# A graph layer's edge preparation: first subtraction behind its own gathers, and all engines one prep tile nearer to the tiles

### Which function is being tuned?

```python
# 3125 nodes, 100000 edges sorted by dst, 16 features in and out
w_m = (efeat @ W_msg + b_msg).reshape(E, 16, 16)
w_a = (efeat @ W_attn + b_attn).reshape(E, 16, 16)
h_src = feat[src][:, :, None]
e1, e2 = w_m * h_src, w_a * h_src
seg_max = segment_max(e2, dst)
ex = exp(e2 - seg_max[dst])
attn = ex / segment_sum(ex, dst)[dst]
ft = segment_sum(e1 * attn, dst).sum(axis=1)
out = layernorm(feat + ft)
```

### What does the change do?

GpSimd issues `rest1(q)` right after the gathers of q, and `rest2(q - 1)` behind it. `LEAD` goes from 8 to 7: ScalarE's round t works on prep tiles t+7, t+6 and t+5, and SyncE stores t+5 in it; the loads of prep tiles keep their place (t+9). The first four prep tiles are finished before the loop, on ScalarE and VectorE, so one `rest2` goes from GpSimd to VectorE.

```diff
-LEAD = PREP_FIRST + 4
+LEAD = PREP_FIRST + 3
@@ SyncE, loop over t
                 q = t + LEAD
-                if q + 1 > PREP_RING:
-                    load_prep(q + 1)
+                if q + 2 > PREP_RING:
+                    load_prep(q + 2)
...
-                store_prep(q - 2)
+                if q - 2 > 1:
+                    store_prep(q - 2)
@@ GpSimd
             def rest2(q):
-                if not PREP_FIRST - 1 <= q < PREPS:
+                if not PREP_FIRST <= q < PREPS:
                     return
...
-                if q == PREP_FIRST - 1:
+                if q == PREP_FIRST:
                     pool.wait_ge(in_rest2, q)
...
-            for q in range(PREPS + 2):
+            for q in range(PREPS + 1):
                 gather_features(q)
-                rest1(q - 1)
-                rest2(q - 2)
+                rest1(q)
+                rest2(q - 1)
@@ ScalarE, before the loop
-            for q in range(PREP_FIRST):
-                if q >= 2:
+            for q in range(PREP_FIRST + 2):
+                if 2 <= q < PREP_FIRST:
                     part1(q)
-                part2(q - 1)
+                if q - 1 < PREP_FIRST:
+                    part2(q - 1)
                 part3(q - 2)
@@ ScalarE, loop over t
-                part1(q)
+                if q >= PREP_FIRST:
+                    part1(q)
...
-                part2(q - 1)
-                part3(q - 2)
+                if q - 1 >= PREP_FIRST:
+                    part2(q - 1)
+                if q - 2 >= PREP_FIRST:
+                    part3(q - 2)
@@ VectorE, before the loop
-            for q in range(PREP_FIRST):
-                rest1(q)
+            for q in range(PREP_FIRST + 1):
+                if q < PREP_FIRST:
+                    rest1(q)
                 rest2(q - 1)
```

### What did one profiled run look like?

How to read it: one execution, slowest core, us unless ns; L and a number is a source line. 1 busy time by engine, 2 the same in 40 slices (tenths; PEclk the granted TensorE clock), 3 DMA queues, 4 the chain that set the end, 5 groups by cost and what they waited for, 6 DMA issues and landing times. The chain is left out here.

```text
span 1497.0 us, 21359 instructions
## 1 busy us (share of the span) xinstructions
PE 1315.1 (88%) x5815; PEld 686.7 (46%) x5815; DVE 1429.5 (95%) x1369; ACT 1053.9 (70%) x2121; POOL 976.5 (65%) x1018
## 2 busy tenths in 40 slices
PE   3448999999999999999999999999999999999820
PEld 2224545554445555445555545554544554544420
DVE  7849999999999999999999999999999999999668
ACT  4137777777777777777777777777777776776454
POOL 5778888888887878888888888888888200000073
PEclk9658999999999999999999999999999999999955
DMA  2234444444445454445544444544444333222152
GB/s 46 57 98 103 133 139 130 133 131 128 133 130 138 130 133 130 125 132 133 136 131 131 131 126 134 141 131 131 132 126 129 122 99 94 94 88 69 57 162 71
DMA packets 173661, 176.64 MB, mean 118 GB/s; under 512 B 47254, under 2 KB 130677, under 8 KB 173544
## 3 DMA queue, kind: packets, MB, share of 16 engines
q1 hardware_dynamic: 142344, 158.29, 33.5%
q0 software_dynamic: 31200, 17.00, 9.5%
HBM read 86.94 MB, written 88.11 MB: 117 GB/s over the span
## 5 line engine op out<-in xcount | busy, mean ns | idle before, releaser
L581 POOL DMA_INDIRECT split<-x_parts,edge_src x784 | 852.2, 1087 | 234.9 <-issue 225.3
L959 PE MATMUL bank_sum<-em,row_onehot 128*128 128x512 f32 x1744 | 843.8, 596 | 0.8 <-ACT sum_rows L780 0.8
L1237 DVE TENSOR_TENSOR em<-bank_prod,h_rows 128x1024 f32<-128x1024 f32 x440 | 514.3, 1208 | 16.2 <-PE bank_prod L947 13.4
L959 PEld LDWEIGHTS bank_sum<-em,row_onehot 128*128 128x128 f32 x1744 | 313.1, 190 | 200.1 <-issue 163.0
L947 PE MATMUL bank_prod<-w_rows,partsT 100*128 100x512 bf16 x880 | 269.1, 388 | 2.0 <-DVE em L1237 2.0
L1255 DVE TENSOR_TENSOR em<-em 128x1024 f32<-128x1024 f32 x220 | 266.7, 1213 | 2.3 <-ACT em L739 2.3
L1280 DVE TENSOR_TENSOR em<-em,bank_max 128x2048 f32<-128x2048 f32 x110 | 250.5, 2277 | 3.7 <-ACT node_max L771 3.6
L739 ACT ACTIVATE em<-em 128x2048 f32<-128x2048 f32 x110 | 210.8, 1916 | 0.9 <-DVE em L1280 0.9
L780 ACT COPY sum_rows<-bank_sum 128x512 f32<-128x512 f32 x218 | 127.6, 586 | 104.3 <-PE bank_sum L959 104.3
L747 ACT CAST partsT<-bank_t 96x512 bf16<-96x512 f32 x220 | 117.2, 582 | 73.5 <-PE bank_t L916 73.2
L947 PEld LDWEIGHTS bank_prod<-w_rows,partsT 100*128 100x128 bf16 x880 | 79.9, 100 | 188.3 <-issue 181.2
(11 more groups left out here) (232 smaller groups left out, 1202.3 us busy)
## 6 DMA issues: line engine op xcount, KB each, us to landing
sums<-sum_rows SPq DMA_DIRECT2D x110, 512.0 KB
rec<-split_records SPq DMA_DIRECT2D x220, 144.0 KB, 2.2
split_records<-split SPq DMA_DIRECT2D x97, 288.0 KB, 2.1
mask<-tile_table SPq DMA_DIRECT2D x110, 192.0 KB, 3.3
split<-x_parts,edge_src POOLq DMA_INDIRECT x784
rel<-tile_table SPq DMA_DIRECT2D x110, 64.0 KB, 3.0
edge_feat<-in_features SPq DMA_DIRECT2D x97, 64.0 KB
flag<-tile_table SPq DMA_DIRECT2D x110, 2.0 KB
```

What stands on the lines that cost most here:

```text
L581: return nc.gpsimd.indirect_dma_start(out, None, src, bass.IndirectOffsetOnAxis(idx, 0))
L959: mm = nc.tensor.matmul(sums_bank(t, g)[:, :], row_onehot[:, t % RING, g, :], em[:, t % RING, s * GROUPS + g, :, :, :].rearrange("p i m o ...
L1237: V.tensor_tensor(em[:, v, 2 * j:2 * j + 2, :, :, :].rearrange("p s i m o -> p s i (m o)"), bank_prod[j % 2][:, :, :].rearrange("p s (i x) ...
```

### How long did it take before?

| | before |
|---|---|
| time, median of 3 | 1500.6 us (1500.48 to 1538.92) |
| profiled execution, its time | 1498.82 us |
| its span | 1497.0 us |
| TensorE busy | 1315.1 us (88%) |
| VectorE busy | 1429.5 us (95%) |
| ScalarE busy | 1053.9 us (70%) |
| GpSimd busy | 976.5 us (65%) |
| indirect gathers, GpSimd | 784 issues, 1087 ns each, 852.2 us |

### What was expected?

The prediction took VectorE to set the tiles' pace, unchanged at 11.84 us. About 9 us recovered at the start, against under 1 us for one more VectorE subtraction, gave 1491.5 us, range 1484 to 1500.

### What happened to the run time?

Run time went down by 0.76%.

| | before | after |
|---|---|---|
| time, median of 4 | 1500.5 us (1499.56 to 1538.92) | 1488.6 us (1488.27 to 1490.39) |
| ratio, after to before | | 0.9924, 95% interval 0.9907 to 0.9941 |
| profiled execution, time and span | 1498.82, 1497.0 us | 1488.62, 1486.7 us |
| VectorE busy | 1429.5 us | 1428.8 us |

The kernel is 12 us (0.8%) faster; the two traced executions differ by 10.2 us, so 1.7 us of the 12 stand in no trace. Executions much above a kernel's fastest, such as the 1538.92 us one here, are left out of the ratios unless all are alike, and where such an execution was the traced one, the whole time is judged by the others.

A forecast was written before the change was run, and what follows sets the result against it.

The forecast's parts named there:

- VectorE sets the pace of the tiles: Streaming tiles: VectorE busy 100.00 of 100 us from 200 to 300 us; pace expected to stay 11.84 us.
- at most 20.8 us of VectorE's waits at the start could come back: Start: VectorE's waits, 13.1 us for products and 7.7 us for the node count, were the most that could be recovered.
- about 9 of them: Start: 7.5 us recovered up to one product plus a little more in the next rounds, 9 us together.
- The estimate of 7.5 us up to one product: Start: 7.5 us recovered up to the wait of 3.66 us before VectorE's product at 105.05 us.
- the rest would be held by the pipeline's filling and by the load of records: Start: pipeline filling and the records load, waiting for a store one round old, keep part of the 20.8 us.
- one more subtraction ahead of the loop: Before the loop: one more subtraction on VectorE, costing under 1 us against the gain.
- The strongest way to the slower side: GpSimd's second subtraction stretches its cycle by 0.2 us over 97 prep tiles: 1511 us; slower by over 2% given 0.04.

### Why was the prediction right?

The main cause of the 12 us is the start, 8.87 us of it. Before, ScalarE's second copy of a prep tile waited there for a subtraction that GpSimd issued only behind the eight gathers of the next prep tile, 20.1 us in five waits; behind ScalarE hung the stores, the flag loads, TensorE and VectorE. After, that wait is gone, and VectorE's forward maximum of tile 3 comes 9.77 us earlier, 8.87 us counted from its `c_mark`, an instruction ahead of all that the change moves but one subtraction of VectorE's. That it is GpSimd's place in time is shown by moving only that: with 16 more gathers ahead of GpSimd's first prep tile the kernel after took 1.0005 (0.9982 to 1.0029) of the time before, and with 8 more the kernel before took 10.8 us longer.

Point by point:

- That VectorE sets the pace of the tiles and the change leaves it alone: right. It was busy 100.00 of 100 us between 200 and 300 us in both kernels, and a round took 11.84 us in both.
- That at most 20.8 us of VectorE's waits at the start could come back, about 9 of them: right. The two waits, 13.1 and 7.7 us, became 8.0 and 4.2, so 8.6 us came back. The estimate of 7.5 us up to one product was 8.1 (105.05 to 96.96 us), 0.90 of it from ahead of `c_mark`. That the whole kernel won 3 us more than the 9 forecast was not foreseen; beside the start's 8.87 us stand those 0.90, the two smaller terms below (2.69 won, 2.16 lost) and the 1.7 us that no trace shows.
- That the rest would be held by the pipeline's filling and by the load of records, which now waits for a store of a prep tile only one round old: right as far as it goes, and the flags (rows of a table that SyncE loads for TensorE in each round) hold it too. SyncE sends them behind the store of the mask table and the load that needs it, and TensorE waits for them. In the kernel after (start us, us):

```profile
80.58 0.65 SPq L527 DMA_DIRECT2D tile_table<-c_tab  x1
...
83.45 0.34 SPq L466 DMA_DIRECT2D mask<-tile_table  x1
...
84.31 0.34 SPq L494 DMA_DIRECT2D flag<-tile_table  x1
84.68 0.26 SPq L496 DMA_DIRECT2D partsT<-tile_table  x1
...
87.36 0.26 PE L933 MATMUL bank_t<-big,flag 8*128 8x128 bf16 x1 [6.04 <-DMA partsT<-tile_table]
```

  The wait for that store is recorded on SyncE's load of a later prep tile, which goes into the buffer of the stored tile and stands just ahead of the load of records. SyncE's own waits from 40 to 150 us, before and then after:

```profile
SPq L419 <- DMA split_records<-split: 0.8, 1, 0.8
...
SPq L419 <- DMA split_records<-split: 7.9, 5, 2.5
```

  One of them, 2.0 us up to the load at 76.35 us, is ahead of the flags above.

- That one more subtraction ahead of the loop costs VectorE under 1 us: right. From the start of its last first subtraction there to the first instruction behind the subtractions it was 0.51 us before (51.87 to 52.38) and 1.02 after (50.74 to 51.76), 0.5 us more.
- The prediction counted the two steps of 10.7 us by which GpSimd's deadline moves, one by GpSimd's order and one by the smaller lead, and didn't ask whether one is enough. It is, for the start: with GpSimd's new order alone the stretch from `c_mark` to tile 3 was 10.3 and 10.8 us shorter, with the smaller lead alone 8.06 us, with both 8.87. With either alone ScalarE's wait for GpSimd was already down to 0.5 us or none, and TensorE waited 9.4 to 10.1 us for flags. The smaller lead even seems to cost the start about 2 us: in the traces with it SyncE waited 7.9 and 8.2 us for stores one round old, with the order alone 1.6 and 1.7. No run took that wait alone away.
- The strongest way to the slower side was named as a cycle of GpSimd 0.2 us longer, through the wait for a copy of the same round; no row gave the 0.2. In the kernel after it did not come: GpSimd waited for ScalarE once at the start, 1.6 us, and then only at its last prep tile. A longer round did come in other kernels, by another way: with 8 more gathers on the kernel after, GpSimd's subtractions fell beside VectorE's products of two SBUF operands, the round was 12.31 us and the kernel took 1529.5 us. The second step, which the start doesn't need, may be what keeps the kernel after clear of this (all of its four executions took 1488 to 1491 us, while 15 of 20 executions of the three kernels with GpSimd only one step earlier took over 1520: the order alone, the lead alone, and the 8 more gathers; of the kernel before it was 7 of 41); that is argued from few executions, not shown.

Two smaller terms are not settled by an experiment. From tile 3 to tile 108 the kernel after won 2.69 us: six single rounds before and two after took over 11.9 us, 3.2 and 0.5 us more together. Before, TensorE waited for flags 2.9 us in six waits between 200 and 1200 us, after 0.5 us in one, which would fit the slack that GpSimd now has, or chance. After the last tile 2.16 us were lost again in the final division, where ScalarE, after, waits 8.7 us for the gathers of the sums; the change has no part there, and it was not tried.

### What carries over to other kernels?

In a loop that several engines share, find the copy whose wait ends last at the start and ask how far ahead of its need its producer works: in program order, work for a later tile that stands ahead of the needed instruction (here eight gathers, about 10 us) is part of the wait. Two changes that release the same wait don't add up; price the next limit behind it first. And an engine that is off the critical path has a place in time beside the one that sets the pace: a shift of it can cost more over all rounds (0.47 us in each, 41 us in all here) than it wins at the start.

### What did the runs show of the hardware?

- GpSimd and VectorE hold each other up. Beside VectorE's instructions of two SBUF operands, GpSimd's subtraction of 128x128 took 1.41 us instead of 0.43, and VectorE's took 1.44 instead of 1.22 and 0.91 instead of 0.68; beside VectorE's `em<-em,bank_max`, which reads one operand from PSUM, the same subtraction took 0.43 to 0.45 us and that instruction 2.28 us, no longer than without it (2.27). The Trainium skill, page "SBUF — State Buffer", section "SBUF: two separate sides", says that VectorE with two SBUF inputs and a GpSimd instruction that reads SBUF take a shared pair of ports in turns, each for its whole instruction. The trace agrees: with 8 more gathers on the kernel after, the 1.41 us subtraction begins at 704.49 us and ends at 705.90, behind the product that ends at 705.60.
- Of the eight gathers of a round, one is longer than the others, and it too ends just behind an instruction of VectorE. In the kernel after:

```profile
715.87 1.07 POOL L582 DMA_INDIRECT split<-x_parts,edge_src  x1 [0.31 <-issue]
...
717.25 1.97 POOL L582 DMA_INDIRECT split<-x_parts,edge_src  x1 [0.30 <-issue]
...
718.32 0.68 DVE L1276 TENSOR_TENSOR chunk_max<-max 128x512 f32<-128x512 f32 x1
...
719.52 0.94 POOL L582 DMA_INDIRECT split<-x_parts,edge_src  x1 [0.30 <-issue]
```

It ends at 719.22 us, 0.22 after the chunk maximum (719.00); the gathers beside the products before it took 0.94 to 1.07 us. With it GpSimd's cycle, 10.67 us at the start, comes to VectorE's round of 11.84. That this leaves GpSimd next to no room to catch up once it is late is an inference; the one run in which a wait pushed it 6.8 us back agrees, since ScalarE then waited for it 53 times from 200 to 1100 us.
